# Reciprocals and group joins through PSUM, w_1 of the last block loaded first, block 2's second values among its peaks, fewer dummy matmuls

### What is the reference?

```python
# block 2 (block 1 alike, with grouped keys and values)
qkv = (x @ w_qkv + b_qkv) * gamma_qkv
attn = softmax(q @ k.T * D ** -0.5)
out = attn @ v
x = x + gamma1 * g_msa * gamma_attn_out * (out @ w_proj + b_proj)
h = ln(x) * (1 + sc_mlp) + sh_mlp
x = x + gamma2 * g_mlp * (gelu(h @ w_fc1 + b_fc1) @ w_fc2 + b_fc2)

# block 3, the last
scores = q @ k.T / sqrt(hd)
scores = scores - torus_dist[:, None] * torus_scale[None, :, None, None]
attn = nan_to_num(softmax(where(pad, -1e30, scores)))
out = (attn @ v) @ Wout
x = x + out
x = x + (gelu(ln(x) @ W1 + b1) @ W2 + b2)
```

### What was edited?

Six things are changed. (1) In the last block the DMA of `w_1` and `w_2` is issued ahead of the eight small ones of `w_o`. (2) GpSimd scales the distances of heads 6 and 8 ahead of the first split of `w_1`, and no longer 6 behind it and 8 behind the second. (3) Of the dummies, `WARM_LAST` (ahead of the last block's scores) falls from 16 to 5, and `WARM_SHIFT` of block 2 from 5 to 2. (4) Block 2 projects its second chunk of values at step 3 among the peaks, as block 1 does, and no longer ahead of them all. (5) A turned denominator's reciprocal is written in place in PSUM and copied from there to `rec_x`; in blocks 1 and 2 an odd group's product goes to PSUM and is added from there to the even group, and the semaphore of the joined pair is that of the odd group. (6) In block 0, `split_k(0, 1)` stands ahead of `store_values(0, 0)`.

```diff
-WARM_SHIFT = 5
+WARM_SHIFT = {1: 5, 2: 2}
-WARM_LAST = 16
+WARM_LAST = 5
...
                 loads = [lambda: load_proj(l, 0), lambda: load_proj(l, 1), lambda: load_w1(l), lambda: load_w2(l)]
+                if l == LAST:
+                    loads = loads[2:] + loads[:2]
...
                     scale_dist(2)
                     scale_dist(4)
+                    scale_dist(6)
                     for m in range(F // D):
+                        scale_dist(8 + 2 * m)
                         split_w1(m)
-                        scale_dist(6 + 2 * m)
-                    scale_dist(14)
...
-                pe.wait_ge(S["out_joined"], pair(l, 0, p))
+                pe.wait_ge(S["out_normed"], group(l, 2 * p + 1))
...
-                        keep_warm(TS[2 - l], WARM_SHIFT)
-                    if s == V1_AT and l == 1:
+                        keep_warm(TS[2 - l], WARM_SHIFT[l])
+                    if s == V1_AT:
                         project_v(l, 1)
...
-                if l != 1:
+                else:
                     project_v(l, 1)
...
-                V.reciprocal(rec[:, gg % 2, :, :], den).then_inc(S["rec_ready"], 1)
+                den = ps[:, W[1], 0:NC].rearrange("p (i j e) -> p i j e", i=CT, j=GH)[:, :, :, col:col + 1]
+                V.reciprocal(den, den).then_inc(S["rec_ready"], 1)
                 dve.wait_ge(S["rec_ready"], n)
-                own = slice(HD, Q4) if gg % 2 else slice(0, HD)
-                wide = rec[:, gg % 2, :, :].unsqueeze(3).broadcast_to([P, CT, GH, HD])
-                TT(rec_x[:, gg % 2, :, :].rearrange("p i (j e) -> p i j e", j=GH)[:, :, :, own], wide, wide, ALU.max).then_inc(S["rec_spread"], 1)
+                V.tensor_copy(own_columns(gg), den.broadcast_to([P, CT, GH, HD])).then_inc(S["rec_spread"], 1)
...
-                if l < LAST:
+                if l < LAST and g % 2 == 0:
                     TT(o, o, r, ALU.mult).then_inc(S["out_normed"], 1)
+                elif l < LAST:
+
+                    TT(r, o, r, ALU.mult).then_inc(S["out_scaled"], 1)
+                    dve.wait_ge(S["out_scaled"], (group(l, gg)) // 2)
+                    TT(va[:, c, g - 1, :], va[:, c, g - 1, :], r, ALU.add).then_inc(S["out_normed"], 1)
                 else:
...
             split_k(0, 0)
             split_q(0, 0)
+            split_k(0, 1)
             store_values(0, 0)
-            split_k(0, 1)
             split_q(0, 1)
```

More of the change, by code:

```diff
@@ L289, in blocks_kernel @@
                  "peak_ready max_cleared max_done max_joined shift_turned shift_kept shift_set scores_ready exp_done values_done out_taken "
-                 "dtr_ready rec_cleared rec_ready rec_spread spread_ready out_normed out_joined guard_ready "
+                 "dtr_ready rec_cleared rec_ready rec_spread spread_ready out_scaled out_normed guard_ready "
                  "proj_done x_added1 x_added2 x1_ready x2_ready hid_summed hid_rounded hid_split mlp_used "
@@ L411, in den_col @@
             return 0 if gg % 2 else HD
-        def pair(l, c, p):
-            return PAIRS * (2 * (l - 1) + c) + p + 1
         def k_head(l, i):
@@ L1019, in proj @@
                 else:
-                    pe.wait_ge(S["out_joined"], pair(l, c, PAIRS - 1))
+                    pe.wait_ge(S["out_normed"], group(l, c * G + G - 1))
                 if l == 0 and c:
@@ L1737, in slot_free, with own_columns, spread_rec, reciprocals @@
                     dve.wait_ge(S["max_cleared"], 1)
-            def spread_rec(l, gg, den):
-                n = group(l, gg)
+            def own_columns(gg):
+                own = slice(HD, Q4) if gg % 2 else slice(0, HD)
+                return rec_x[:, gg % 2, :, :].rearrange("p i (j e) -> p i j e", j=GH)[:, :, :, own]
+            def spread_rec(g, den):
+                V.reciprocal(rec[:, g % 2, :, :], den).then_inc(S["rec_ready"], 1)
+                dve.wait_ge(S["rec_ready"], group(LAST, g))
+                wide = rec[:, g % 2, :, :].unsqueeze(3).broadcast_to([P, CT, GH, HD])
+                TT(own_columns(g), wide, wide, ALU.max).then_inc(S["rec_spread"], 1)
+            def reciprocals(l, gg):
+                n, col = group(l, gg), den_col(gg)
+                dve.wait_ge(S["dtr_ready"], n)
                 if n == 1:
                     dve.wait_ge(S["rec_cleared"], 1)
-                V.reciprocal(rec[:, gg % 2, :, :], den).then_inc(S["rec_ready"], 1)
+                den = ps[:, W[1], 0:NC].rearrange("p (i j e) -> p i j e", i=CT, j=GH)[:, :, :, col:col + 1]
+                V.reciprocal(den, den).then_inc(S["rec_ready"], 1)
                 dve.wait_ge(S["rec_ready"], n)
-                own = slice(HD, Q4) if gg % 2 else slice(0, HD)
-                wide = rec[:, gg % 2, :, :].unsqueeze(3).broadcast_to([P, CT, GH, HD])
-                TT(rec_x[:, gg % 2, :, :].rearrange("p i (j e) -> p i j e", j=GH)[:, :, :, own], wide, wide, ALU.max).then_inc(S["rec_spread"], 1)
-            def reciprocals(l, gg):
-                dve.wait_ge(S["dtr_ready"], group(l, gg))
-                spread_rec(l, gg, ps[:, W[1], 0:NC].rearrange("p (i j e) -> p i j e", i=CT, j=GH)[:, :, :, den_col(gg)])
+                V.tensor_copy(own_columns(gg), den.broadcast_to([P, CT, GH, HD])).then_inc(S["rec_spread"], 1)
             def normalise(l, gg):
@@ L1758, in normalise @@
                 r = ps[:, spread_bank(l, gg), 0:NC]
-                if l < LAST:
+                if l < LAST and g % 2 == 0:
                     TT(o, o, r, ALU.mult).then_inc(S["out_normed"], 1)
+                elif l < LAST:
+                    TT(r, o, r, ALU.mult).then_inc(S["out_scaled"], 1)
+                    dve.wait_ge(S["out_scaled"], (group(l, gg)) // 2)
+                    TT(va[:, c, g - 1, :], va[:, c, g - 1, :], r, ALU.add).then_inc(S["out_normed"], 1)
                 else:
-                    low = low32[:, gg % 2, :]
+                    low, at = low32[:, gg % 2, :], 5 * (g // 2) + 2 * (g % 2)
                     TT(o, o, r, ALU.mult).then_inc(S["guard_ready"], 1)
-                    dve.wait_ge(S["guard_ready"], 2 * gg + 1)
+                    dve.wait_ge(S["guard_ready"], at + 1)
                     TSC(low, o, 0.0, None, ALU.min).then_inc(S["guard_ready"], 1)
[L1767 to L1772, removed]
+                    dve.wait_ge(S["guard_ready"], at + 2)
+                    STT(out=o, in0=o, scalar=0.0, in1=low, op0=ALU.max, op1=ALU.add).then_inc(S["guard_ready" if g % 2 else "out_normed"], 1)
+                    if g % 2:
+                        dve.wait_ge(S["guard_ready"], at + 3)
+                        TT(va[:, c, g - 1, :], va[:, c, g - 1, :], o, ALU.add).then_inc(S["out_normed"], 1)
             def attention(l):
@@ L1838, in attention3 @@
                             dve.wait_ge(S["p3_ready"], GU * (g + 1))
-                            spread_rec(LAST, g, den3[:, :, GH * g:GH * (g + 1)])
+                            spread_rec(g, den3[:, :, GH * g:GH * (g + 1)])
                     u = s - LAG3T
```

### Where does the old version spend its time?

How to read it: one execution, slowest core, us unless ns; L and a number is a source line. 1 busy time by engine, 2 the same in 40 slices (tenths; PEclk the granted TensorE clock), 3 DMA queues, 4 the chain that set the end, 5 groups by cost and what they waited for, 6 DMA issues and landing times. The chain is left out here.

```text
span 381.7 us, 7434 instructions; the slowest of 8 cores (377.1 to 381.7 us)
## 1 busy us (share of the span) xinstructions
PE 351.2 (92%) x2746; PEld 282.8 (74%) x2746; DVE 258.9 (68%) x624; ACT 213.7 (56%) x449; POOL 156.5 (41%) x243
## 2 busy tenths in 40 slices
PE   8999899899999999999988999999999976889986
PEld 7588678898876765688987776755989964455776
DVE  3652675858998875377479898845585765699542
ACT  4654343622675768745554765776654446689162
POOL 3599464100029308452100168049160422997020
PEclk9999999999999999999999999999999999699999
DMA  7899359924134300000164252000000646000000
GB/s 183 273 309 309 127 137 214 200 69 119 48 121 134 111 8 0 2 2 1 36 183 129 55 181 86 1 4 2 5 2 0 171 115 212 2 0 2 3 2 27
DMA packets 15032, 34.20 MB, mean 90 GB/s; under 512 B 2234, under 2 KB 11259, under 8 KB 12940
## 3 DMA queue, kind: packets, MB, share of 16 engines
q1 hardware_dynamic: 14484, 33.26, 30.7%
q10 hardware_dynamic: 512, 0.46, 0.4%
HBM read 25.91 MB, written 0.28 MB: 69 GB/s over the span
## 5 line engine op out<-in xcount | busy, mean ns | idle before, releaser
L1347 ACT ACTIVATE probsT<-ps 128x512 f32<-128x512 f32 x128 | 73.8, 600 | 37.1 <-PE ps L975 33.7
L975 PE MATMUL ps<-q_ring,k_ring 128*128 128x256 f32 x256 | 54.9, 298 | 2.1 <-ACT probsT L1347 1.8
L588 POOL TENSOR_TENSOR rstd<-veps,neg_half 128x2 f32<-128x2 f32 x15 | 10.5, 701 | 112.3 <-DVE veps L1584 101.2
L975 PEld LDWEIGHTS ps<-q_ring,k_ring 128*128 128x128 f32 x256 | 41.8, 189 | 13.2 <-ACT probsT L1347 7.3
L1721 DVE TENSOR_REDUCE neg_max<-ps 128x1 f32<-128x512 f32 x64 | 41.3, 684 | 9.4 <-PE ps L922 9.4
L618 POOL TENSOR_TENSOR w_lo<-w,w_hi 128x256 fp32r<-128x256 f32 x64 | 46.7, 761 | 0.0
L1407 ACT ACTIVATE hid_hi<-ps,vec 128x256 fp32r<-128x256 f32 x56 | 26.5, 474 | 31.8 <-PE ps L1158 31.4
L1711 DVE TENSOR_REDUCE neg_part<-ps 128x2 f32<-128x512 f32 x64 | 40.0, 683 | 4.7 <-PE ps L913 4.7
L1851 DVE TENSOR_TENSOR hid_lo<-ps,hid_hi 128x256 fp32r<-128x256 f32 x56 | 23.2, 421 | 23.0 <-ACT ps L1408 23.0
L988 PE MATMUL ps<-probsT,v_aug 128*32 128x256 f32 x512 | 34.3, 385 | 0.0
L612 POOL CAST w_hi<-w 128x256 fp32r<-128x256 f32 x64 | 24.4, 426 | 22.5 <-DMA w<-in_w 22.5
(11 more groups left out here) (171 smaller groups left out, 834.2 us busy)
## 6 DMA issues: line engine op xcount, KB each, us to landing
w<-in_w SPq DMA_DIRECT2D x8, 1024.0 KB, 7.6
q_ring<-stage SPq DMA_DIRECT2D x29, 128.0 KB, 2.4
ada_rest<-in_ada_w SPq DMA_DIRECT2D x1, 3584.0 KB, 28.2
k_ring<-stage SPq DMA_DIRECT2D x22, 128.0 KB, 2.4
q_ring<-zeros_ones SPq DMA_DIRECT2D x5, 512.0 KB, 9.0
k_ring<-zeros_ones SPq DMA_DIRECT2D x5, 512.0 KB, 19.2
w_qkv<-in_wqkv SPq DMA_DIRECT2D x3, 768.0 KB, 5.0
rows<-in_rows SPq DMA_DIRECT2D x1, 1152.0 KB, 15.2
```

The source lines that it names most:

```text
L975: last = mm(ps[:, TS[u % 2], NC * j:NC * (j + 1)], k_ring[:, k_head(l, i), P * kt:P * (kt + 1)], q_ring[:, c, i, :], start=True, stop=True)
L1347: A(probsT[:, prob_tile(u), :], ps[:, TS[u % 2], :], ACT.Exp).then_inc(S["exp_done"], 1)
```

### What were the times without the change?

| | before |
|---|---|
| time, median of 2 runs | 386.95 us (386.74 to 387.16) |
| the profiled execution's own time | 383.55 us |
| its span, slowest of 8 cores | 381.7 us (377.1 to 381.7) |
| mean granted clock of the cores | 0.988 to 0.997 |
| PE busy | 351.2 us (92%) |
| PEld busy | 282.8 us (74%) |
| DVE busy | 258.9 us (68%) |
| ACT busy | 213.7 us (56%) |
| POOL busy | 156.5 us (41%) |
| HBM traffic | 25.91 MB read, 0.28 MB written |

### What happened to the run time?

Change in run time: -2.4%.

| | before | changed |
|---|---|---|
| time, median | 389.65 us (385.27 to 413.22, 10 runs) | 377.89 us (377.23 to 378.86, 11 runs) |
| the profiled execution's own time | 383.55 us | 377.93 us |
| its span, slowest core | 381.7 us | 376.0 us |

The ratio is 0.9757, with a 95% interval of 0.9718 to 0.9795: the kernel is faster by 2.4%. The scatter is part of the result: 1.6 us between the changed kernel's lowest and highest; before, nine of ten lie within 7 us and the tenth, at 413.22 us, stays unexplained, since the times of its cores are not on record.

The account below looks back on a forecast made before the run. TensorE was taken to bound projections and MLPs, waits in front of VectorE the last block's attention. Terms 4 + 1.5 + 2 + 1.0 + 0.3 = 8.8 us, taken as 8.4, gave 378.5 us, range 374.5 to 384.0.

Parts of the forecast that it names:

- The wait for head 6's distance: Last block's attention: VectorE's 4.04 us wait behind GpSimd's split of w_1 should go with the new orders, 4 us.
- the slow clock behind it: Last block, behind the stall: granted clock 0.74 and 0.83 for 4 us each; most of that loss stays away, 1.5 us.
- Fewer dummies ahead of the last scores: Last block: eleven dummies fewer are 2.6 us, but the last keys must land, so scores begin about 2 us sooner.
- the way in which the forecast saw the kernel ending slower: Last attention: fewer dummies and an idle gap hold TensorE at half speed 20 us or more, adding about 10 us: 389 us.
- Block 2's second values among the peaks: Block 2: VectorE's 1.56 us wait, values moved among the peaks and three dummies fewer, counted as 1.0 us.
- The PSUM forms of reciprocal and join: Reciprocal and join: swap instructions of about equal length, mostly beside the path, 0.2 us.

### Why the time was right and one term of the sum was wrong

The kernel was forecast at 378.5 us and took 377.89, with a ratio of 0.9757. Three causes make the gain: a wait for a distance removed, an instruction that is no longer held, and a sooner start of two attentions. The forecast had the first and the third.

**The main cause: two kinds of wait of VectorE for GpSimd were removed.** One is in order: a distance that VectorE needs stood behind a split that waited for a DMA. The other is in the memory: an instruction that reads SBUF twice was held while GpSimd ran. With the first put back in the changed kernel (`w_1` loaded last and head 6's distance behind its split) the time was 383.3 us, where the changed kernel took 377.9 and 375.5 in the two runs of it; the second taken out of the kernel before, alone, brought its median from 389.2 to 384.1 us on one chip.

**The wait for head 6's distance (forecast 4 us, and 1.5 us for the slow clock behind it): right.** On the core the forecast was made from, the last attention took 64.56 us before, and 58.57 us with the new orders and all 16 dummies: 6.0 us for the two terms' 5.5. The eight cores took 60.6 to 65.5 us before, and all end at 58.5 to 58.9, so most had less to lose and one had more. The forecast credited both orders together; the runs show that either is enough: with GpSimd's order alone that stretch took 58.6 to 59.7 us, with the DMA order alone 59.0 to 60.1. With both old orders back, and the scores starting sooner, VectorE waited 3.1 to 6.8 us for head 6 where it had waited 1.4 to 5.0, and the stretch took 62.2 to 65.9 us: a sooner start in front of an unmoved wait is lost in it.

**Fewer dummies ahead of the last scores (forecast 2 us): right where the clock holds, and not everywhere.** A core that keeps its clock takes 56.6 us for the last attention with 5 dummies and 58.6 with 16, so 2.0 us less. But with 5 dummies three of eight cores in the profiled execution fell to a granted clock of 0.50 to 0.67 in a stretch of 4 us at the start of the scores, 0.50 being the 1.2 GHz level throughout. Over all ten profiles the clock fell there on 10 of 32 cores with 5 dummies and on none of 48 with 16. A fall at this place is the way in which the forecast saw the kernel ending slower, at 389 us, with half speed for 20 us or more. It happened and cost a core 0.9 us (57.5 us where others took 56.6), not 10: it amounted to some 3 to 7 us of half speed (an estimate from the granted clocks of the stretches), and in those stretches VectorE was busy for 3.2 to 4.0 of 4 us as well, so it probably set the pace as much as TensorE did. The idle gap ahead of the scores, which the forecast blamed, isn't what decides: one core with a gap of 1.30 us kept its clock, and one with no gap (in a second profile) lost it. The Trainium skill (TensorE: Matmul & The Clock Gate, Part 1) says that the clock follows how busy TensorE has recently been, and that its windows run free, so that the same kernel varies; the trace agrees in that identical code fell on some cores and not on others.

**Block 2's second values among the peaks (forecast 1.0 us): right in kind, and about half of it on most cores.** Its attention took 62.9 us on most cores and 64.4 on a few with the values ahead of the peaks, 62.4 and 63.2 with them among the peaks: 0.5 and 1.2 us. Together with the fewer dummies it is worth 2.0 us on the slowest core, 377.5 against 375.5 us on one chip, where the forecast had 3.0 for the two.

**The PSUM forms of reciprocal and join (forecast 0.2 us): the step that failed.** The forecast compared instruction lengths in one profile of before, where the spread of the reciprocals took 0.29 us at best and under 1 us at worst, and called the exchange even. Put in alone, these forms took the median from 389.2 to 384.1 us (2.9 us by the ratio, 0.9925) and the scatter from 16 us to 3. In the executions of before in which no core ended above 384 us, 3 of 17, they gain nothing that shows (median 384.4 us): the whole term is in the others. The reason is that a record of one good execution doesn't show a rare event that eight cores and a slowest-core metric make common. Caught in a profile (the kernel before with GpSimd's order alone changed), the spread, `max(rec, rec)` with both inputs in SBUF, took 8.45 us on one core, beginning inside an unbroken run of GpSimd and ending as that run ended; that core ended at 386.0 us and the rest at 374.2 to 376.7. Caught again with the DMA order alone changed: 8.23 us on one core of another profile, again to the end of GpSimd's run. Read once from PSUM, the copy took 0.29 us in all 18 records of each core, with GpSimd's run around it as before. The Trainium skill (SBUF — State Buffer, Who interferes with whom) has the rule: VectorE's second SBUF input comes through a read port that it shares with GpSimd, an exclusive lock, and an instruction with at most one SBUF input, outside the two-port modes, doesn't contend. The trace agrees on who is held; it differs on how long, since by that section the engine that came first keeps the lock for its whole instruction, and here VectorE was held through some twelve instructions of GpSimd. That it is this instruction is shown by putting it alone back into the changed kernel: three executions at 376.7 to 377.2 us, three at 383.8 to 384.0, with one or two cores far behind the rest in each of these. In the unchanged kernel itself no trace holds the event; there it is inferred from the same instruction, the scatter, and the scatter's end when the instruction goes.

**Why the total held all the same: in part by luck.** The forecast's base was two executions at 386.95 us; the median of ten was 389.65. Against the former the gain was 9.1 us for a forecast of 8.4, against the latter 11.8. Without a held spread, the forecast's other terms give less evenly what they promised. On one chip the kernel before took 384.1 us (median of the five of eleven executions in which no core ended above 384 us) and the changed one 375.5: 8.6 us. The two profiled executions of before and changed, neither with a held spread, took 383.55 and 377.93 us: 5.6 us. There the core that the forecast was made from gained 8.6 us, 381.7 to 373.1, but the slowest one was now another, whose last attention took 58.7 us with a late start and a fallen clock. The base of 386.95 us lies 3.4 us above the profiled execution, so it probably held the missed term already, and that filled what the other terms lacked there.

What stays open: why the spread is held through some twelve GpSimd instructions in one execution and for less than 1 us in the next, and why the joins, which read SBUF twice as well, never showed more than 0.71 us; and what made the one execution of before at 413.22 us and the one of the changed kernel at 406.85.

### What carries over to other kernels?

Put work that another engine waits for ahead of work that waits for a DMA in an in-order queue, and judge an extra on the start (a sooner first instruction) only after the next wait behind it has been moved too. Where GpSimd runs long unbroken stretches, keep VectorE's instructions to one SBUF input, the other from PSUM. With eight cores and the slowest one counting, look at the spans of every core in every execution before trusting one profile: here a core above 384 us stood in 14 of 17 executions, and none in the profile that the forecast was read from, so a scatter of single cores is a term of the sum.

### What did the runs show of the hardware?

- A VectorE instruction of 0.29 us with two SBUF inputs was held for 8.45 and 8.23 us, not for one GpSimd instruction of 0.7 us but through some twelve of them (the second half of the eight that began at 226.44 us, and the eight behind them), until GpSimd stopped. In the other profiles, and on the other cores of these two, the same instruction took 0.29 to 1.2 us.
- A single hold costs more than its length: block 2's attention rose from 63.0 us to 73.6, since TensorE ran dry and its granted clock was 0.64 from 230 to 240 us and 0.85 from 240 to 250.
- With 2.46 us of dummies ahead of the thin start of the scores the granted clock fell there on 10 of 32 cores in four profiles (three, one, three and three of eight); with 4.91 us of dummies on none of 48 in six. The idle gap in front of the scores (0 to 1.44 us) did not sort the cores that fell from those that didn't.
